# Strip 1's loads behind strip 0's, eight warming matmuls, and strip 1's layer 0 in later slots

## The chip, the core and the metric

One core of one Trainium2 chip runs the kernel. The metric is the device time of one execution in microseconds (us), as the median of several runs. Engine names: PE is TensorE, DVE is VectorE, ACT is ScalarE, POOL is GpSimd (PoolE), SP is SyncE, which here only issues DMAs.

## The reference

A recommendation tower. For each of 512 rows, 32 embeddings of 32 values are gathered from 32 tables; two layers of pairwise products follow (a compressed interaction network), are summed over the 32 values, joined with 16 dense values, and go through three dense layers.

```python
e = jnp.stack([tbl_0[ids[:, 0]], ..., tbl_31[ids[:, 31]]], axis=1)      # (512, 32, 32)

def _cin_forward(inputs, filters):
    x0 = inputs
    prev = inputs
    outs = []
    for W in filters:                                   # (1, 1024, 128), (1, 4096, 128)
        z = jnp.einsum('bhd,bmd->bhmd', x0, prev)
        b, h, m, d = z.shape
        z = z.reshape(b, h * m, d)
        cur = jnp.einsum('bpd,pn->bnd', z, W[0])
        cur = jax.nn.relu(cur)
        prev = cur
        outs.append(cur)
    result = jnp.concatenate(outs, axis=1)
    return jnp.sum(result, axis=-1)

h = jnp.concatenate([z, dense_ctx], axis=1)
h = jnp.maximum(h @ W_top1 + b_top1, 0.0)
h = jnp.maximum(h @ W_top2 + b_top2, 0.0)
y = h @ W_top3
```

## The kernel before

The 512 rows are 8 tiles of 64. A tile's 32 embedding values are 4 strips of 8, so a strip is 512 columns (64 rows x 8 values) and there are 32 strips. The five engines run separate programs that are written out by hand and meet only through semaphores.

**Getting x.** POOL gathers a tile with 16 indirect DMAs (`gather`), PE transposes it (`turn_x`), ACT copies the result to SBUF (`copy_x`, into xt), and SP stores it to a scratch tensor x_rows in HBM (`store_x`). From there each strip is loaded with rows shifted and repeated: `load_shift(a)` (L295) issues four loads x_four of 64 KB, four loads x_shift of 256 KB (`load_near`, L286) and three far loads x_shift of 64 KB (L308). Two buffers take turns. For strip 0 the work is split: SP issues the four big loads (L346) and ACT the x_four and the far ones (L462, L466), as soon as the strip's own stores have landed. SP goes on to `load_shift(1)` at L347, with no wait but that for the stores of the tile.

**Layer 0** of a strip (`layer1` and `layer1_far` in the code, L634 and L640). ACT copies x_four to the PSUM bank ps_four (`copy_four`); DVE makes three products z (`product`, L494: the first and the third 128x1024, the second 96x512) once the shift loads have landed; ACT and DVE split the far part into a high and a low half (`far_high`, `far_low`); PE multiplies the four tiles of z (L638) and the far part (L642) into ps0; ACT and DVE take the result as a high and a low part, cur0_hi (`take_cur0`, L379) and cur0_lo (L521), and DVE adds it up (acc0).

**Layer 1** of a strip is 32 quads on PE. A quad is three matmuls of 128x512 (L648 to L650: high by low, high by high, low by high). 16 of them go to act_sums, two PSUM banks that ACT empties with four scalings each (`scale_quad`, L405) into scaled; POOL adds those up for each half strip, five adds to `part` (`add_pair`, L246). The other 16 go to vec_sums, four banks that DVE takes in a chain of multiply-adds which starts from part (`chain_quads`, L565).

**The order.** `step(a)` stands in the programs of PE, ACT and DVE. PE's has 16 slots: in slot s of step a it runs the quad for DVE of that place (none in step -1) and the quads for ACT up to `ahead(unit)` (L208), which is 10 to 13 units ahead. In certain slots it also runs strip a+2's layer 0, `TILE_SLOTS` and `FAR_SLOT`; ACT does `far_high`, `copy_four` and `take_cur0` in fixed slots of its own. So strip 1's layer 0 lies in step -1, among the ten quads for ACT that run ahead of the first quad for DVE. In step -1 the first quad comes in slot 6, and one in each slot after.

```python
TILE_SLOTS = (7, 8, 10, 11)
FAR_SLOT = 13
FAR_HIGH_SLOT = 7
FOUR_SLOT = 11
FIRST_FOUR_SLOT = 6
```

**Warming.** Between the transposes and strip 0's layer 0, PE runs `WARMING` matmuls whose result no one reads (L713), into a bank of vec_sums.

Of the kernel before, what the change touches and what calls it, by code (L numbers as in the profile page):

```python
# [55 lines left out]
LEAD = 13  # L56
FIRST_LEAD = 10
LEAD_STEP = 4
WARMING = 5
FAR_ROWS = 3 * FIELDS  # L60
ACT_BANKS = 2
VEC_BANKS = 4
# [7 lines left out]
TILE_SLOTS = (7, 8, 10, 11)  # L70
FAR_SLOT = 13
TURN_SLOT = 3
FAR_HIGH_SLOT = 7
XS_SLOTS = (1, 5, 9, 15)
FOUR_SLOT = 11
FIRST_FOUR_SLOT = 6
DMA = 16


def build_cin_tower(nc: bass.Bass, dense_t, ids, bases, table, w_top1, b_top1, w_top2, b_top2, w_top3,  # L80
# [3 lines left out]
    STRIPS = TILES * PER_TILE  # L84
# [9 lines left out]
    with ExitStack() as ctx:  # L94
# [6 lines left out]
        def sem(name):  # L101
            return ctx.enter_context(nc.semaphore(name))
# [74 lines left out]
        shift_in = [sem(f"shift_in{s}") for s in range(2)]  # L177
# [25 lines left out]
        SHIFT_DMAS = SHIFTS // ST + FAR_ROWS // FIELDS  # L203
# [4 lines left out]
        def ahead(unit):  # L208

            if unit < 0:  # L210
                return max(0, unit + 1 + FIRST_LEAD)
            return min(UNITS, unit + 1 + min(LEAD, FIRST_LEAD + (unit + 1) // LEAD_STEP))
# [13 lines left out]
        def turned_in(a):  # L226

            t, k = divmod(a + PER_TILE - 1, PER_TILE)
            return t if k == 0 and 0 < t < TILES else None
# [46 lines left out]
        def _(sp):  # L276
# [9 lines left out]
            def load_near(a):  # L286
                at = x_rows[a, 0:1, :]
                for sq in range(SHIFTS // ST):
                    rows = slice(sq * FIELDS, (sq + 1) * FIELDS)
                    sp.dma_start(x_shift[rows, a % 2, 1:].rearrange("p t c -> p (t c)"),  # L290
                                 bass.AP(at.tensor, at.offset + ST * sq * COLS,
                                         [[COLS, FIELDS], [1, ST * COLS]]),
                                 ).then_inc(shift_in[a % 2], DMA)

            def load_shift(a):  # L295
                t, s = a // PER_TILE, a % 2
                sp.wait_ge(x_stored, (t + 1) * STORE_DMAS * DMA)
                if a >= 2:
                    sp.wait_ge(z_ready, PIECES * (a - 1))
                at = x_rows[a, 0:1, :]  # L300
                for sq in range(SHIFTS // ST):
                    rows = slice(sq * FIELDS, (sq + 1) * FIELDS)
                    sp.dma_start(x_four[rows, s], bass.AP(at.tensor, at.offset, [[COLS, FIELDS], [1, COLS]]),
                                 ).then_inc(four_in[s], DMA)
                load_near(a)
                for copy in range(FAR_ROWS // FIELDS):
                    rows = slice(copy * FIELDS, (copy + 1) * FIELDS)
                    sp.dma_start(x_shift[rows, s, FAR],  # L308
                                 bass.AP(at.tensor, at.offset + SHIFTS * COLS, [[COLS, FIELDS], [1, COLS]]),
                                 ).then_inc(shift_in[s], DMA)  # L310
# [33 lines left out]
            store_x(0, 1, PER_TILE, x_stored, HALVES)  # L344
            sp.wait_ge(first_stored, STORE_DMAS * DMA)
            load_near(0)  # L346
            load_shift(1)  # L347
            for a in range(2, STRIPS):

                turn = turned_in(a - 3)  # L350
# [11 lines left out]
        def _(act):  # L362
# [18 lines left out]
            def take_xs(t, part):  # L381

                d2, f2 = divmod(part, FOLD)
                if part == 0:
                    act.wait_ge(gathered[t], JOINED * DMA)
                    if t >= 2:
                        act.wait_ge(chained, 2 * STTS * PER_TILE * (t - 1))
                        act.wait_ge(act_scaled, 2 * HALF * PER_TILE * (t - 1))
                dims = emb[f2 * ROWS:(f2 + 1) * ROWS, t].rearrange("p f (e two k) -> p f e two k", two=FOLD, k=PER_TILE)
                nc.scalar.copy(xs[d2 * ROWS:(d2 + 1) * ROWS, t % 2, f2 * JOINED:(f2 + 1) * JOINED],  # L390
                               dims[:, :, :, d2, :]).then_inc(xs_ready, 1)

            def scale_quad(j):

                c, e, q = place(j)
                p = j // HALF
                act.wait_ge(act_sums_ready, j + 1)
                if j % (2 * HALF * PER_TILE) == 0:
                    act.wait_ge(xs_ready, XS_PARTS * (c // PER_TILE + 1))
                if j == HALF:  # L400
                    act.wait_ge(w1_ready, W1_PARTS)
                if j % HALF == 0 and p >= 2:
                    act.wait_ge(part_added, POOL_STEPS * (p - 1))
                for i in range(QUAD):
                    last = nc.scalar.activation(scaled[:, p % 2, q, e % 2, i * MAPS:(i + 1) * MAPS],  # L405
                                                act_sums[:, j % ACT_BANKS, i * MAPS:(i + 1) * MAPS], ACT.Copy,
                                                scale=factor(c, QUAD * q + i, e))
                last.then_inc(act_scaled, 1)
# [7 lines left out]
            def far_high(a):  # L416

                if a >= 1:
                    act.wait_ge(l0_done, a)

                act.wait_ge(z_ready, PIECES * a + 2)
                nc.scalar.copy(far[:], far_whole).then_inc(far_hi_ready, 1)

            def step(a):
                turn = turned_in(a)
                for slot in range(SLOTS):
                    unit = SLOTS * a + slot
                    for j in range(ahead(unit - 1), ahead(unit)):
                        scale_quad(j)
                    if slot in XS_SLOTS and (a + 2) % PER_TILE == 0 and 0 < a + 2 < STRIPS:  # L430
                        take_xs((a + 2) // PER_TILE, XS_SLOTS.index(slot))
                    if slot == TURN_SLOT and turn is not None:
                        copy_x(turn)
                    if slot == FAR_HIGH_SLOT and a + 2 < STRIPS:
                        far_high(a + 2)
                    if a == -1 and slot == FIRST_FOUR_SLOT:
                        copy_four(1)
                    if slot == FOUR_SLOT and a + 3 < STRIPS:
                        copy_four(a + 3)
                    if slot == FAR_SLOT and a + 2 < STRIPS:  # L440
                        take_cur0(a + 2)


# [181 lines left out]
        def _(pe):  # L625
# [8 lines left out]
            def layer1(a, t):  # L634
                pe.wait_ge(z_ready, PIECES * a + (1, 1, 3, 3)[t])
                if t == 0 and a >= 1:
                    pe.wait_ge(acc0_done, a)
                nc.tensor.matmul(ps0[:], w0[:, t, :], z[:, 1 + t, :], start=(t == 0), stop=False)  # L638

            def layer1_far(a):  # L640
                pe.wait_ge(far_ready, a + 1)
                nc.tensor.matmul(ps0[:], w0_far[:], far[:], start=False, stop=True).then_inc(l0_done, 1)  # L642
# [30 lines left out]
            def step(a):  # L673
                turn = turned_in(a)
                for slot in range(SLOTS):
                    unit = SLOTS * a + slot
                    if unit >= 0:
                        quad_for_vec(unit)
                    for j in range(ahead(unit - 1), ahead(unit)):
                        quad_for_act(j)  # L680
                    if a + 2 < STRIPS:
                        if slot == TURN_SLOT and turn is not None:
                            pe.wait_ge(acc0_done, a + 2)
                            turn_x(turn)
                        if slot in TILE_SLOTS:
                            if slot == TILE_SLOTS[0] and turn is not None:
                                pe.wait_ge(x_copied, turn + 2)
                            layer1(a + 2, TILE_SLOTS.index(slot))
                        if slot == FAR_SLOT:
                            layer1_far(a + 2)  # L690
                    if a == STRIPS - 1 and slot in (7, 9, 11):
                        m = (slot - 7) // 2
                        if m == 0:
                            pe.wait_ge(top_in, TOP_DMAS * DMA)
                            pe.wait_ge(pooled0_ready, TILES)
                            pe.wait_ge(acc0_done, STRIPS)
                        if m < ACT_BANKS:
                            pe.wait_ge(act_scaled, UNITS - ACT_BANKS + m + 1)
                        top_early(m)
# [11 lines left out]
            pe.wait_ge(first_stored, STORE_DMAS * DMA)  # L711
            for n in range(WARMING):
                nc.tensor.matmul(vec_sums[:, 0, :], ident[:], w0[:].rearrange("p t n -> p (t n)"), start=True, stop=True)  # L713
# [70 lines left out]
```

## Time and profile before

| | us |
|---|---|
| median of 3 runs | 899.31 |
| lowest and highest | 898.93 and 899.45 |
| the profiled execution, device time | 902.83 |
| the profiled execution, span | 901.0 |
| PE busy | 861.1 (96%) |
| DVE busy | 752.1 (83%) |
| POOL busy | 723.0 (80%) |
| ACT busy | 658.2 (73%) |

The span is the time from the first to the last instruction of one execution, taken by the hardware profiler; all rows below are of that execution and count from its start. A busy share is an average over the whole span. PE's records of one matmul can overlap the next, so the start to start distance is the pace. A float32 matmul (L638, L713) has two records. The granted clock, PEclk, is the share of TensorE's full clock that the chip granted.

### The profile page before, as it was taken

Reading aid. Unit: us, or ns where it says so; the run is one execution under the profiler, and the core shown is the slowest. Engines: PE = TensorE matmul, PEld = TensorE weight load, DVE = VectorE, ACT = ScalarE, POOL = GpSimd, SP = SyncE. Lnnn points to the kernel's source line nnn. Section 1 sums busy time; section 2 is a strip of 40 time slices with the busy share of each in tenths; the row PEclk is TensorE's granted clock in tenths of the full one; section 3 lists DMA queues with packets and bytes.
Section 4 is the critical chain, followed back from the end, with each engine's and each line's share of the span. In section 5 each row is a group of like instructions: output and inputs, shape, how many; then the busy total and the mean of one; then the engine's idle time right before and its main releaser. Section 6 shows DMA issues by size and latency. Waiting matters only on the chain.

```text
span 901.0 us, 13302 instructions
## 1 busy us (share of the span) xinstructions
PE 861.1 (96%) x3462; PEld 648.7 (72%) x3462; DVE 752.1 (83%) x2296; ACT 658.2 (73%) x2199; POOL 723.0 (80%) x452
## 2 busy tenths in 40 slices
PE   0589999999999999999999999999999999999998
PEld 0247777777777777777777777777777777777863
DVE  0328899888999999888998989888988989889882
ACT  2167788777877788777877777777887778777832
POOL 6749998888888888888888888888877777777750
PEclk9899999999999999999999999999999999999999
DMA  7850432206320342306230243306320152200000
GB/s 186 189 112 4 112 81 46 59 4 155 71 70 4 78 92 58 71 3 156 69 71 3 51 107 71 71 4 146 79 57 13 23 129 68 68 1 1 1 1 0
DMA packets 41329, 58.32 MB, mean 65 GB/s; under 512 B 22052, under 2 KB 29572, under 8 KB 37157
## 3 DMA queue, kind: packets, MB, share of 16 engines
q1 hardware_dynamic: 36677, 54.88, 26.3%
q0 software_dynamic: 4096, 2.11, 1.8%
q10 hardware_dynamic: 480, 0.49, 0.2%
q8 instruction: 27, 0.44, 0.2%
q14 instruction: 49, 0.40, 0.1%
HBM read 54.29 MB, written 3.15 MB: 64 GB/s over the span
## 4 chain that ended last, share of the span: by engine, by line
PE 94%; POOL 2%; DMA 1%; DVE 1%; issue 1%; ACT 1%; ACTq 0%; SPq 0%
PE vec_sums L648 13%; PE vec_sums L649 13%; PE act_sums L648 13%; PE vec_sums L650 13%; PE act_sums L650 13%; PE act_sums L649 13%; PE ps L638 13%; POOL emb L241 2%; DMA x_shift<-x_rows 1%; PE ps L642 1%; PE vec_sums L737 1%; DVE cur L565 1%; PE act_sums L732 0%; PE ps L631 0%; ACT scaled L405 0%
## 5 line engine op out<-in xcount | busy, mean ns | idle before, releaser
L405 ACT ACTIVATE scaled<-act_sums,xs 128x128 f32<-128x128 f32 x2048 | 585.0, 370 | 172.9 <-PE act_sums L650 172.3
L565 DVE SCALAR_TENSOR_TENSOR cur<-vec_sums,xs,cur 128x128 f32<-128x128 f32 x1920 | 522.5, 340 | 36.4 <-PE vec_sums L650 35.0
L253 POOL TENSOR_TENSOR scaled<-scaled 128x1024 f32<-128x1024 f32 x192 | 461.3, 2403 | 101.5 <-ACT scaled L405 95.3
L648 PE MATMUL vec_sums<-w_lo,cur_hi 128*128 128x512 f32 x512 | 250.9, 490 | 0.4 <-DVE cur L565 0.4
L648 PE MATMUL act_sums<-w_lo,cur_hi 128*128 128x512 f32 x512 | 202.0, 394 | 1.9 <-DVE cur_lo L521 1.5
L649 PE MATMUL vec_sums<-w_hi,cur_hi 128*128 128x512 f32 x512 | 200.2, 391 | 0.0
L650 PE MATMUL vec_sums<-w_hi,cur_lo 128*128 128x512 f32 x512 | 200.1, 391 | 0.0
L650 PE MATMUL act_sums<-w_hi,cur_lo 128*128 128x512 f32 x512 | 200.1, 391 | 0.0
L649 PE MATMUL act_sums<-w_hi,cur_hi 128*128 128x512 f32 x512 | 199.7, 390 | 0.0
L241 POOL DMA_INDIRECT emb<-table,ids_sb x128 | 123.8, 967 | 34.3 <-issue 24.8
L638 PE MATMUL ps<-z,w 128*128 128x512 f32 x256 | 134.6, 610 | 7.3 <-DVE z L508 7.3
L648 PEld LDWEIGHTS vec_sums<-w_lo,cur_hi 128*128 128x128 f32 x512 | 96.3, 188 | 46.1 <-DVE cur L565 16.5
L649 PEld LDWEIGHTS vec_sums<-w_hi,cur_hi 128*128 128x128 f32 x512 | 96.3, 188 | 44.5 <-issue 29.6
L648 PEld LDWEIGHTS act_sums<-w_lo,cur_hi 128*128 128x128 f32 x512 | 96.4, 188 | 26.6 <-ACT scaled L405 2.9
L649 PEld LDWEIGHTS act_sums<-w_hi,cur_hi 128*128 128x128 f32 x512 | 96.2, 188 | 21.6 <-issue 1.1
L650 PEld LDWEIGHTS vec_sums<-w_hi,cur_lo 128*128 128x128 f32 x512 | 96.1, 188 | 21.4
L650 PEld LDWEIGHTS act_sums<-w_hi,cur_lo 128*128 128x128 f32 x512 | 96.3, 188 | 20.1
L256 POOL TENSOR_TENSOR scaled<-scaled 128x512 f32<-128x512 f32 x64 | 90.5, 1414 | 5.0
L508 DVE TENSOR_TENSOR z<-x_shift,ps_four 128x1024 f32<-128x1024 f32 x64 | 77.3, 1207 | 10.9 <-DMA x_shift<-x_rows 8.6
L565 DVE SCALAR_TENSOR_TENSOR cur<-vec_sums,xs,part 128x128 f32<-128x128 f32 x128 | 41.2, 342 | 32.0 <-PE vec_sums L650 28.0
L638 PEld LDWEIGHTS ps<-z,w 128*128 128x128 f32 x256 | 49.6, 194 | 22.0 <-DVE z L508 8.6
L261 POOL TENSOR_TENSOR part<-scaled 128x256 f32<-128x256 f32 x64 | 47.2, 737 | 5.0
(65 smaller groups left out, 310.4 us busy)
## 6 DMA issues: line engine op xcount, KB each, us to landing
x_shift<-x_rows SPq DMA_DIRECT2D x128, 256.0 KB, 4.8
x_four<-x_rows SPq DMA_DIRECT2D x124, 64.0 KB, 2.9
x_shift<-x_rows SPq DMA_DIRECT2D x93, 64.0 KB, 5.1
x_rows<-xt SPq DMA_DIRECT2D x21, 128.0 KB, 2.2
emb<-table,ids_sb POOLq DMA_INDIRECT x128, 2.4
scaled<-w SPq DMA_DIRECT2D x4, 512.0 KB, 6.4
wt<-W_top SPq DMA_DIRECT2D x2, 512.0 KB
x_rows<-xt SPq DMA_DIRECT2D x3, 96.0 KB, 2.1
```

The costliest lines, as they stand in the source:

```text
L241: nc.gpsimd.indirect_dma_start(out=emb[:, t, f, :], out_offset=None, in_=table, in_offset=bass.IndirectOffsetOnAxis(ap=ids_sb[:, t, f:f + ...
L253: nc.gpsimd.tensor_tensor(total, total, halves[:, n], ALU.add).then_inc(part_added, 1)
L256: nc.gpsimd.tensor_tensor(total[:, :, 0:2 * MAPS], total[:, :, 0:2 * MAPS], total[:, :, 2 * MAPS:4 * MAPS], ALU.add).then_inc(part_added, 1)
L261: nc.gpsimd.tensor_tensor(part[:, p % 2], four[:, :, 0], four[:, :, 1], ALU.add).then_inc(part_added, 1)
L405: last = nc.scalar.activation(scaled[:, p % 2, q, e % 2, i * MAPS:(i + 1) * MAPS], act_sums[:, j % ACT_BANKS, i * MAPS:(i + 1) * MAPS], AC ...
L508: nc.vector.tensor_tensor(z[:, tiles], x_shift[:, s, tiles], ps_four[:].unsqueeze(1).to_broadcast([P, ST // 2, COLS]), ALU.mult).then_inc( ...
L565: nc.vector.scalar_tensor_tensor(out=cur1[:, c % 2, e, :], in0=vec_sums[:, unit % VEC_BANKS, i * MAPS:(i + 1) * MAPS], scalar=factor(c, QU ...
L638: nc.tensor.matmul(ps0[:], w0[:, t, :], z[:, 1 + t, :], start=(t == 0), stop=False)
L642: nc.tensor.matmul(ps0[:], w0_far[:], far[:], start=False, stop=True).then_inc(l0_done, 1)
L648: nc.tensor.matmul(bank, hi, w1_lo[:, maps], start=True, stop=False)
L649: nc.tensor.matmul(bank, hi, w1_hi[:, maps], start=False, stop=False)
L650: return nc.tensor.matmul(bank, lo, w1_hi[:, maps], start=False, stop=True)
```

## The change

Four things. SP waits for all seven loads that count on strip 0's semaphore `shift_in[0]` (the four big ones of its own and the three far ones of ACT) before it issues strip 1's loads. Eight warming matmuls run, not five. In step -1 alone, strip 1's four z matmuls stand in slots 11 to 14 and its far matmul in 15. ACT's steps for it follow: `copy_four(1)` in slot 8, `far_high(1)` in slot 12, `take_cur0(1)` in slot 15. (`take_cur0` in the diff's last hunk on ACT carries the far slot.) The step numbers of all later strips are as they were.

```diff
-WARMING = 5
+WARMING = 8
+FIRST_TILE_SLOTS = (11, 12, 13, 14)
+FIRST_FAR_SLOT = 15
+FIRST_FAR_HIGH_SLOT = 12
...
-FIRST_FOUR_SLOT = 6
+FIRST_FOUR_SLOT = 8
...
             load_near(0)
+            sp.wait_ge(shift_in[0], SHIFT_DMAS * DMA)
             load_shift(1)
...
-                    if slot == FAR_HIGH_SLOT and a + 2 < STRIPS:
+                    if slot == (FAR_HIGH_SLOT if a >= 0 else FIRST_FAR_HIGH_SLOT) and a + 2 < STRIPS:
                         far_high(a + 2)
...
-                    if slot == FAR_SLOT and a + 2 < STRIPS:
+                    if slot == (FAR_SLOT if a >= 0 else FIRST_FAR_SLOT) and a + 2 < STRIPS:
                         take_cur0(a + 2)
...
-                        if slot in TILE_SLOTS:
-                            if slot == TILE_SLOTS[0] and turn is not None:
+                        tile_slots = TILE_SLOTS if a >= 0 else FIRST_TILE_SLOTS
+                        if slot in tile_slots:
+                            if slot == tile_slots[0] and turn is not None:
                                 pe.wait_ge(x_copied, turn + 2)
-                            layer1(a + 2, TILE_SLOTS.index(slot))
-                        if slot == FAR_SLOT:
+                            layer1(a + 2, tile_slots.index(slot))
+                        if slot == (FAR_SLOT if a >= 0 else FIRST_FAR_SLOT):
                             layer1_far(a + 2)
```

On PE, from strip 0's far matmul on, before (a quad is the three matmuls w_lo,cur_hi to w_hi,cur_lo; ps<-z,w is a matmul of layer 0):

```order
L642 MATMUL ps<-far,w_far 128x512
L648 MATMUL act_sums<-w_lo,cur_hi 128x512
L649 MATMUL act_sums<-w_hi,cur_hi 128x512
L650 MATMUL act_sums<-w_hi,cur_lo 128x512
L648 MATMUL act_sums<-w_lo,cur_hi 128x512
L649 MATMUL act_sums<-w_hi,cur_hi 128x512
L650 MATMUL act_sums<-w_hi,cur_lo 128x512
L638 MATMUL ps<-z,w 128x512
L648 MATMUL act_sums<-w_lo,cur_hi 128x512
```

The same engine now, from the sixth quad to the end of strip 1's second z matmul:

```order
L652 MATMUL act_sums<-w_lo,cur_hi 128x512
L653 MATMUL act_sums<-w_hi,cur_hi 128x512
L654 MATMUL act_sums<-w_hi,cur_lo 128x512
L642 MATMUL ps<-z,w 128x512
L652 MATMUL act_sums<-w_lo,cur_hi 128x512
L653 MATMUL act_sums<-w_hi,cur_hi 128x512
L654 MATMUL act_sums<-w_hi,cur_lo 128x512
L642 MATMUL ps<-z,w 128x512
```

Strip 1's first z matmul stood behind two quads and stands behind six; then a z matmul and a quad take turns, and the far matmul comes behind the tenth quad, just ahead of the first quad for DVE.

On ACT, from strip 0's cur_hi on, before (four scalings of act_sums are one quad; ps_four<-x_four is `copy_four`, far<-z is `far_high`):

```order
L379 ACTIVATE cur_hi<-ps 128x512 [waits l0_done]
L405 ACTIVATE scaled<-act_sums,xs 128x128 [waits xs_ready,act_sums_ready]
L405 ACTIVATE scaled<-act_sums,xs 128x128 x3
L414 COPY ps_four<-x_four 128x512 [waits z_ready,four_in1]
L405 ACTIVATE scaled<-act_sums,xs 128x128 [waits act_sums_ready]
L405 ACTIVATE scaled<-act_sums,xs 128x128 x3
L422 CAST far<-z 96x512 [waits z_ready,l0_done]
```

And now, from the end of the third quad's scalings to strip 1's far_high:

```order
L409 ACTIVATE scaled<-act_sums,xs 128x128 x3
L418 COPY ps_four<-x_four 128x512 [waits z_ready,four_in1]
L409 ACTIVATE scaled<-act_sums,xs 128x128 [waits act_sums_ready]
L409 ACTIVATE scaled<-act_sums,xs 128x128 x3
L409 ACTIVATE scaled<-act_sums,xs 128x128 [waits act_sums_ready]
L409 ACTIVATE scaled<-act_sums,xs 128x128 x3
L409 ACTIVATE scaled<-act_sums,xs 128x128 [waits act_sums_ready]
L409 ACTIVATE scaled<-act_sums,xs 128x128 x3
L418 COPY ps_four<-x_four 128x512 [waits z_ready,four_in0]
L409 ACTIVATE scaled<-act_sums,xs 128x128 [waits act_sums_ready]
L409 ACTIVATE scaled<-act_sums,xs 128x128 x3
L426 CAST far<-z 96x512 [waits z_ready,l0_done]
```

The copy for strip 1 moved from behind the first quad to behind the third, and the far copy, which was behind the second, comes after the seventh. The copy for strip 2 keeps its slot behind the sixth.

## Rows read from the trace of the kernel before

**Rows 1.** The page: the span.
```profile
span 901.0 us, 13302 instructions
```

**Rows 2.** Busy time by stretch: stretch, length, each engine's busy us, PEclk, DMA share, GB/s.
```profile
68.00:880.00 812.00, 811.27 (x3336) 623.72 (x3335) 732.60 (x2268) 627.90 (x2124) 679.19 (x409) 1.00 0.26 58
...
885.40:888.70 3.30, 3.30 (x5) 1.35 (x4) 0.00 (x0) 1.17 (x2) 0.00 (x0) 0.51 0.00 0
```

**Rows 3.** The chain that ended last, 30 to 59 us: start, us, what.
```profile
30.44 7.64 DMA x_shift<-x_rows
38.10 1.23 DVE z L508
...
39.38 6.75 PE ps L638 x8
46.13 0.24 PE ps L642
...
48.31 2.24 issue
...
57.54 0.86 PE ps L638 x2
58.41 0.23 PE act_sums L648
```

**Rows 4.** Busy time by stretch, from 28 to 55.9 us.
```profile
28.00:38.00 10.00, 6.38 (x10) 2.40 (x10) 1.47 (x2) 0.80 (x2) 7.76 (x8) 1.00 0.99 239
32.00:38.80 6.80, 2.38 (x6) 0.76 (x4) 0.70 (x1) 0.59 (x1) 5.28 (x6) 0.99 1.06 268
38.90:45.60 6.70, 6.22 (x9) 2.61 (x9) 2.83 (x4) 0.62 (x1) 4.96 (x6) 0.50 1.04 231
45.70:52.40 6.70, 2.86 (x11) 1.41 (x10) 3.13 (x5) 3.29 (x10) 1.88 (x2) 1.00 0.64 130
52.60:55.90 3.30, 3.30 (x7) 1.72 (x6) 1.58 (x2) 1.62 (x5) 0.00 (x0) 0.52 0.24 60
```

**Rows 5.** Timeline, SP's and ACT's DMA issues of strips 0, 1, 3; a stretch's busy time.
```profile
27.71 0.33 ACTq L462 DMA_DIRECT2D x_four<-x_rows  x1
...
29.49 1.44 ACTq L466 DMA_DIRECT2D x_shift<-x_rows  x3
30.14 1.91 SPq L303 DMA_DIRECT2D x_four<-x_rows  x4
...
53.58 1.70 SPq L303 DMA_DIRECT2D x_four<-x_rows  x4
57.17 1.35 SPq L308 DMA_DIRECT2D x_shift<-x_rows  x3
...
62.00:63.00 1.00, 0.94 (x4) 0.45 (x4) 0.00 (x0) 1.00 (x5) 1.00 (x1) 1.00 0.01 2
```

**Rows 6.** Timeline, 27 to 70 us: start, us, engine, line, operation, [idle before <-releaser].
```profile
27.83 6.55 PE L713 MATMUL vec_sums<-w,ident 128*128 128x512 f32 x10 [1.78 <-DMA x_rows<-xt]
39.84 1.21 DVE L508 TENSOR_TENSOR z<-x_shift,ps_four 128x1024 f32<-128x1024 f32 x1
47.86 0.47 PE L648 MATMUL act_sums<-w_lo,cur_hi 128*128 128x512 f32 x1 [1.50 <-DVE cur_lo L521]
48.84 1.14 ACT L405 ACTIVATE scaled<-act_sums,xs 128x128 f32<-128x128 f32 x4 [1.84 <-PE act_sums L650]
49.85 0.61 ACT L414 COPY ps_four<-x_four 128x512 f32<-128x512 f32 x1
52.46 0.62 ACT L422 CAST far<-z 96x512 fp32r<-96x512 f32 x1 [0.93 <-DVE z L504]
58.12 7.46 POOL L253 TENSOR_TENSOR scaled<-scaled 128x1024 f32<-128x1024 f32 x3 [10.23 <-ACT scaled L405]
63.73 0.40 PE L648 MATMUL vec_sums<-w_lo,cur_hi 128*128 128x512 f32 x1
...
67.92 0.61 DVE L565 SCALAR_TENSOR_TENSOR cur<-vec_sums,xs,part 128x128 f32<-128x128 f32 x2 [3.23 <-POOL part L261]
```

## The prediction, before the changed kernel had run

> **What bounds the kernel now.** I read the page first, then the busy time over long stretches, then the chain of waits over the first 70 us, and last the timeline around each link of it. All times are from the start of one execution whose span is 901.0 us [rows 1]. It took 902.8 us by the device clock, 3.5 above the median of the runs, 899.3; I work out a difference and take it off the median.
>
> From 68 to 880 us TensorE (PE) is busy 811.3 of 812 us [rows 2]. So nothing in the middle can be won or lost except PE's own work, which the change leaves alone, and whatever makes PE reach its steady stream earlier ends the kernel earlier by as much. The change touches only the stretch from 27.8 us to about 70. There the reader should see this chain [rows 3]: strip 0's last load, issued at 30.44, lands at 38.10; VectorE (DVE) makes the products z; PE runs strip 0's layer 0 from 39.38 for 6.75 us, four matmuls at 1.7 each, where the same matmul takes 0.86 at 57.54; then ScalarE (ACT) and DVE split the result and the first quad starts at 47.86 [rows 6]. Then comes a hole: two quads, nothing for 2.24 us, a slow restart [rows 3], and the first quad for VectorE (a matmul into vec_sums) only at 63.73 [rows 6].
>
> The clock explains half of it [rows 4]: 1.00 from 32 to 38.8 us, 0.50 from 38.9 to 45.6, 1.00 again to 52.4, 0.52 from 52.6 to 55.9. These are the two levels 2.4 and 1.2 GHz. Before the first fall PE had been idle from 34.38, the end of the five warming matmuls [rows 6], for 5.0 us; before the second it worked 2.86 of 6.7 us.
>
> **Warming.** Three more matmuls of 512 columns at 0.86 [rows 3] end the warming at 34.38 + 2.57 = 36.95. They cost nothing as long as strip 0's products come later. They leave the banks and the rest untouched.
>
> **SP's wait.** Strip 1's loads used to follow at once, from 30.14 [rows 5]. Now they wait until strip 0's seven have landed. Behind the wait stand strip 1's eleven loads and every later store and load on SP. What strip 0 gains is shown by no row; I bound it. From 28 to 38 us the engines moved 239 GB/s for 10 us, 2.39 MB [rows 4]. Strip 0 is four loads of 256 KB and seven of 64, 1.51 MB; the stores of x still running take some 0.2, eight gathers 0.13. That leaves 0.55 MB of strip 1, which at 239 GB/s is 2.3 us, if all of it had been served in front of strip 0's last byte. The other end is 0, if none was (nothing excludes it, since SP's four big loads for strip 0 stood ahead of strip 1's). I take 1.05, near the middle, for other rows give it too: strip 3's loads, the same bytes with nothing beside them, are issued from 53.58 and the engines are idle (0.01) from 62 [rows 5], 8.4 us later. Strip 0's are issued from 27.71 on ACT and, four in the 1.9 us before 30.14, from 28.2 on SP, so their last byte should come at 36.1 to 36.6, and its landing some tenths later: 37.05.
>
> One rule bears on this by itself. The Trainium skill (DMA: Bandwidth & Descriptors, Queues, rings and completion order) says that each DMA engine takes turns between the queues that have work and serves one queue in its order, so that only ACT's loads meet strip 1's. By that rule the gain would be nearer 0.5 and the sum 0.5 smaller; no row here separates the two.
>
> z then starts at 37.05, and the first matmul of layer 0 1.28 later, as before (38.10 to 39.38), at 38.33. That is 1.4 us after the warming ends instead of 5.0, so I take the clock to stay full. Four matmuls are 3.43, the far one 0.23 [rows 3]. DVE's third product ends 2.95 after the first starts [rows 6], at 40.0, and the third matmul wants it at 40.05; far is ready at 40.7, wanted at 41.76. From the end of the far matmul to the first quad it was 47.86 - 46.37 = 1.49. So the first quad starts at 38.33 + 3.66 + 1.49 = 43.48, **4.4 us earlier** (1.05 by the loads, 3.3 by the clock).
>
> **Strip 1's layer 0 later.** Count from the first quad's start, S. Prices [rows 3, 6]: a quad 3 x 0.23 = 0.69 on PE, its four scalings on ACT start 0.98 after it and take 1.14, copy_four 0.61, far_high 0.62, a PoolE add 2.49. Quad i waits for ACT to be done with quad i-2. Before, ACT ran copy_four after its first quad, and PE's next work, the first matmul on strip 1's z, stood ahead of quad 2; hence the hole, since z was started only when the hole ended, at 50.55 or S + 2.69. Now:
> - ACT scales quads 0, 1, 2 at 0.98, 2.12, 3.25, copies ps_four 4.38 to 4.99, scales 3, 4, 5 to 8.38, copies ps_four for strip 2 until 9.0, scales 6 to 10.14, copies far to 10.76, scales 7, 8 to 13.03, then 9 to 14.5, then takes cur0_hi to 15.1.
> - DVE's z runs from 5.05 to 8.1, so it is ready before PE asks.
> - PE: quads 2 to 5 start at 2.2, 3.33, 4.46, 6.2; the z matmuls at 6.9, 8.45, 10.0, 11.55 with quads 6, 7, 8 between them and 9 behind; far at 13.1; the first quad for VectorE at **13.33**. Before it was 63.73 - 47.86 = 15.87.
> - PoolE adds from 6.2, 8.7 and 12.0 (the last one waits for quad 7's scaling, 11.9), and gives the first part at 16.6. DVE's chain starts at 16.75; before, 67.92 - 47.86 = 20.06. cur0_lo and the sum, at 15.1 to 16.4, fit ahead. The fifth quad for VectorE, which needs the chain's first eight, starts at 19.7.
> PE gains 2.5 at the first quad for VectorE; I take **2.4**, as small waits on ACT may remain. The bounds are 0 and 5.3: the 15.87 hold only 10 quads, four z matmuls and a far one, 10.6 at full clock. The moved copy_four for strip 2 now waits in ACT's order for z of strip 1, 8.1, but comes at 8.38. No DMA is issued by these steps. The copies and the split have PE's quads as cover; if that cover went, each would cost its 0.6.
>
> **Cover for the later loads.** Strip 1's eleven loads now start at 37.1 and, at strip 3's pace, land by 46.3. z of strip 1 wants them at S + 5.0 = 48.5. So 2.2 us of slack stand where there were 6. Strip 2's follow on SP at 42.4, to land by 53; their z is wanted at S + 19, 62. ACT's queue carries no later load.
>
> **Sum.** 4.4 + 2.4 = 6.8 us: 901.0 becomes 894.2, and the median **892.5**. 0.2% of the time, what a measurement of this kernel can tell, is 1.8 us.
>
> **Rivals.**
> - *The clock falls once all the same* (25%). For it: PE still idles 1.4 us before layer 0, 1.5 behind it, and some 0.5 a quad after S, where it waits for ACT, and gaps stood ahead of the second fall too [rows 4]. A slow stretch like that one, 3.3 us of dense work at 0.52, costs half of it, 1.7. **894.2**. The Trainium skill (TensorE: Matmul & The Clock Gate, What's actually happening) says that the gate's phase runs free of the kernel's start, so that the same kernel gets different numbers of slow matmuls. By that rule the runs would scatter by up to this 1.7; the three runs shown lie within 0.5 us, which speaks against it here. The tail has such a stretch too, 885.4 to 888.7 [rows 2]; a shift may free it or not, and that is in the range.
> - *Strip 0 lands no sooner* (12%): SP's wait does nothing for it. z at 38.10, the matmuls at 39.38, an idle gap of 2.4 us, in which the clock falls as before. Then only the second gain is left, 2.4: **896.9**.
> - *Strip 1 lands late* (6%): the wait removed comes back as one on its loads. From a landing at 48.5 on each us costs one; 2 us late is **894.5**. Against: it needs the loads to take over 11.4 us where strip 3's took 9.2.
> - *Slower* (4%): PE never gets back to full clock before VectorE's first quad. Thin work for ACT's pace keeps it at 0.5, where a quad takes 1.28 and a z matmul 1.71: 10 x 1.28 + 4 x 1.71 + 0.43 = 20.1 us from S instead of 15.87, 4.2 lost, while layer 0 at half clock leaves only 1.05 gained by the loads: **902.5**. It decides at 0.5 granted from 38.9 us to 63. Against: at 0.5 the quads are slower than ACT's 1.14, so PE is busy throughout, and after such a stretch the clock rose (55.9).
>
> **Numbers.** The forecast itself has 50%; 3% is for what I do not see. The range reaches down to 890.9 (the tail's slow stretch gone, 1.65) and up to 896.9 (the loads no sooner, or clock lost twice with the loads' lower end, 892.5 + 3.4 + 1.05). Forecast, first three rivals all lie below 897.5, 93%; I give 0.91 to faster, since the second can lose the tail's 1.65 as well; 0.05 same; 0.04 slower.
>
> **What the profile after would show.** Warming ends at 36.95 and PE waits some 1.4 us; DVE's first z at 37.05; layer 0's matmuls at 0.86 each; the first quad at 43.5; no hole after two quads; ps_four copied after three quads; the first quad for VectorE at 56.8; PE gapless after. Wrong would be: z of strip 0 at 38 (loads), 1.7 us matmuls anywhere after 38.3 (clock), DVE waiting for DMA x_shift at 48 (strip 1), or a first gap of PE beyond 70 us.

## The result, and the profile after

The changed kernel took 894.7 us (median of 6 runs, 894.2 to 896.0) where the kernel before, with six runs by then, took 899.1 (897.2 to 900.1). The ratio is 0.9937, 95% interval 0.992 to 0.9954: 4.4 us faster, where 6.8 were forecast. A later series with more runs of both gave 0.9942, 0.9921 to 0.9963, and 4.5 us. The kernels of this document ran in four series, series 2 to 4 each on another chip, and the kernel before was not equally fast in all of them: its means are 899.0, 900.9, 900.3 and 899.8 us. Series 1 is this first result, and the later one is series 4. So a variant is compared with the runs of before in its own series.

This is the page of the profiled execution after. It took 894.5 us by the device clock, close to the median, which the one before (902.8) was not:

```profile
span 892.7 us, 13315 instructions
PE 857.3 (96%) x3468; PEld 647.4 (73%) x3468; DVE 750.6 (84%) x2296; ACT 658.2 (74%) x2199; POOL 722.9 (81%) x452
```

Its busy time by stretch, the same stretches as in [rows 4] and [rows 2] (of the last three columns the first is the granted clock, the second the DMA share):

```profile
32.00:38.80 6.80, 5.99 (x13) 2.27 (x11) 1.20 (x2) 0.59 (x1) 5.06 (x6) 1.00 0.71 162
38.90:45.60 6.70, 5.20 (x15) 2.57 (x15) 3.62 (x5) 1.52 (x4) 5.17 (x6) 1.00 0.92 204
45.70:52.40 6.70, 5.29 (x19) 2.92 (x18) 2.95 (x3) 6.67 (x25) 4.40 (x4) 1.00 1.04 230
52.60:55.90 3.30, 3.30 (x12) 2.06 (x11) 1.25 (x1) 2.88 (x11) 2.75 (x3) 1.00 0.79 194
...
885.40:888.70 3.30, 3.30 (x9) 1.19 (x8) 0.00 (x0) 0.69 (x1) 0.00 (x0) 1.00 0.00 0
```

The clock is full in all of them. Three of them held 0.50 to 0.52 before, the last one in the tail, which the change does not touch. The chain that ended last, to set beside [rows 3]:

```profile
31.29 6.29 DMA x_shift<-x_rows
37.60 1.23 DVE z L512
38.88 3.71 PE ps L642 x8
42.59 0.24 PE ps L646
42.85 0.61 ACT cur_hi L383
43.48 0.70 DVE cur_lo L525
...
51.20 0.86 PE ps L642 x2
```

And its timeline, beside [rows 6]:

```profile
25.74 0.46 PE L635 MATMUL act_sums<-ident,emb 128*128 128x128 f32 x1 [25.74 <-DMA emb<-table,ids_sb]
28.68 9.32 PE L718 MATMUL vec_sums<-w,ident 128*128 128x512 f32 x16 [1.84 <-DMA x_rows<-xt]
44.32 0.47 PE L652 MATMUL act_sums<-w_lo,cur_hi 128*128 128x512 f32 x1 [1.50 <-DVE cur_lo L525]
48.50 0.61 ACT L418 COPY ps_four<-x_four 128x512 f32<-128x512 f32 x1
49.20 1.22 DVE L512 TENSOR_TENSOR z<-x_shift,ps_four 128x1024 f32<-128x1024 f32 x1 [4.43 <-issue]
50.23 0.50 PE L652 MATMUL act_sums<-w_lo,cur_hi 128*128 128x512 f32 x1 [0.59 <-ACT scaled L409]
51.03 1.02 PE L642 MATMUL ps<-z,w 128*128 128x512 f32 x2
57.48 0.40 PE L652 MATMUL vec_sums<-w_lo,cur_hi 128*128 128x512 f32 x1
60.32 0.60 DVE L569 SCALAR_TENSOR_TENSOR cur<-vec_sums,xs,part 128x128 f32<-128x128 f32 x2
```

This execution's transposes began 0.8 us later than before (25.74 against 24.95), so compare distances. About half of that is one gather, the sixth, which took 1.33 us to issue instead of 0.94:

```profile
9.89 0.94 POOL L241 DMA_INDIRECT emb<-table,ids_sb  x1 [0.30 <-issue]
...
10.25 1.33 POOL L244 DMA_INDIRECT emb<-table,ids_sb  x1 [0.30 <-issue]
```

The first line is of before, the second of after. The other profile of the changed kernel and those of its variants with an earlier slot and with ten warming matmuls have it too (1.35 to 1.42), the nine others do not (at most 1.16). Why is open; it costs those kernels some 0.4 us.

Strip 0's last load takes 6.29 us to land, not 7.64. Layer 0 takes 3.71 us instead of 6.75. From the transposes to the first quad it is 18.58 us, before 22.91, which is 4.33 less (forecast 4.4). From the first quad to the first quad for VectorE it is 57.48 - 44.32 = 13.16, forecast 13.33, before 15.87; to DVE's chain 16.0, forecast 16.75, before 20.06. And from there to strip 2's first z matmul it is 0.4 less than before (13.03 before, 12.63 after), which the forecast did not count:

```profile
76.76 1.02 PE L638 MATMUL ps<-z,w 128*128 128x512 f32 x2
...
70.11 1.02 PE L642 MATMUL ps<-z,w 128*128 128x512 f32 x2
```

The first line is again of before, the second of after. The two spans differ by 8.3 us, and these pieces add up to it: 4.33 + 2.71 + 0.40, the slow stretch in the tail that is gone (1.65), less the later transposes (0.79). The work moved as the diff says, and each piece on PE is within 0.3 us of its place in the forecast. The gain between these two executions is larger than the gain between the medians.

### The profile page after: what moved, and what is told of

Same layout as the page of the kernel before. It is cut to its first block, busy times and chain, and to the rows that moved or that the text cites. A ratio compares the mean times of both kernels' runs of the same rounds, so it can differ in the third digit from the quotient of the medians.

```text
span 892.7 us, 13315 instructions
## 1 busy us (share of the span) xinstructions
PE 857.3 (96%) x3468; PEld 647.4 (73%) x3468; DVE 750.6 (84%) x2296; ACT 658.2 (74%) x2199; POOL 722.9 (81%) x452
## 4 chain that ended last, share of the span: by engine, by line
PE 94%; POOL 2%; DMA 1%; DVE 1%; ACT 1%; issue 1%; ACTq 0%; SPq 0%
PE vec_sums L652 13%; PE vec_sums L653 13%; PE act_sums L652 13%; PE vec_sums L654 13%; PE act_sums L654 13%; PE act_sums L653 13%; PE ps L642 12%; POOL emb L244 2%; PE ps L646 1%; PE vec_sums L742 1%; DMA x_shift<-x_rows 1%; DVE cur L569 1%; ACT scaled L409 0%; PE ps L635 0%; DMA emb<-table,ids_sb 0%
## 5 line engine op out<-in xcount | busy, mean ns | idle before, releaser
L642 PE MATMUL ps<-z,w 128*128 128x512 f32 x256 | 130.4, 592 | 0.9 <-DVE z L512 0.9
```

## The experiments

All variants start from the changed kernel or the one before; what is not named is as in that kernel. First the kernel before by itself, and each of the three parts alone.

**The kernel before once more.** No edit.

> The kernel before, unchanged, for its clock. Theory A (the phase of TensorE's clock differs between executions): its profile shows slow stretches at other places than 38.9 to 45.6, 52.6 to 55.9 and 885.4 to 888.7 us, or fewer of them, and a span 1.5 to 3.5 us under 901.0; the timed runs spread over 2 us or more around 899. Theory B (the clock falls at the same places every time, and the 3.5 us between the profiled execution and the median came from elsewhere): the same three stretches, a span near 901.

Its 12 runs went from 897.9 to 903.6, the 35 runs of before beside them from 895.7 to 903.3. The profiled one took 899.5:

```profile
32.00:38.80 6.80, 2.80 (x6) 0.91 (x4) 0.85 (x1) 0.59 (x1) 5.27 (x6) 1.00 1.07 236
40.00:43.20 3.20, 3.20 (x6) 1.20 (x5) 1.58 (x2) 0.42 (x1) 2.29 (x4) 0.52 0.99 195
...
50.30:53.50 3.20, 3.18 (x6) 1.91 (x7) 2.38 (x3) 0.62 (x1) 0.00 (x0) 0.52 0.16 42
...
870.00:890.00 20.00, 18.54 (x61) 10.03 (x61) 9.96 (x32) 3.33 (x5) 0.00 (x0) 1.00 0.00 0
```

The slow stretches are at other places, and there are half as many slow microseconds: theory A. Layer 0 took 5.40 us here, not 6.75, and the tail had no slow stretch. Each run also lists its mean granted clock, and that orders the runs. The medians of the 88 runs of before that list it, by clock: 902.7 us at 0.992 (27 runs), 901.4 at 0.994 (14), 899.5 at 0.996 (31), 898.1 at 0.998 (15), 895.7 at 1.000 (1). The changed kernel: 895.9 at 0.998 (5 runs), 894.6 at 1.000 (8).

The profile on which the prediction rests was at 0.992. It had four stretches of some 3.3 us at half clock, two of them joined in 38.9 to 45.6; this one, at 0.996, had two. A step of 0.002 in the mean clock is one such stretch.

So I put one straight line through all runs of all kernels: a level for each kernel at full clock, and one price for a step of 0.002. The price is 1.58 us, and what remains is 0.4 us a run (one standard deviation). The levels are an estimate from this line; for the kernel before only one run had full clock. The table has every kernel of the study by it. The runs of before in series 1 list no clock and are not in it.

| kernel | series | runs | mean us | under before in its series | level at full clock | mean steps of 0.002 lost |
|---|---|---|---|---|---|---|
| before | 2 | 47 | 900.9 | | 896.4 | 2.8 |
| before | 3 | 23 | 900.3 | | 896.4 | 2.5 |
| before | 4 | 18 | 899.8 | | 896.4 | 2.1 |
| the wait alone | 2 | 12 | 899.4 | 1.5 | 896.0 | 2.2 |
| eight warming alone | 2 | 12 | 899.0 | 1.9 | 896.5 | 1.6 |
| the slots alone | 2 | 12 | 897.5 | 3.3 | 894.8 | 1.75 |
| changed, without the wait | 3 | 6 | 895.8 | 4.5 | 895.0 | 0.5 |
| changed, five warming | 3 | 12 | 896.1 | 4.2 | 894.25 | 1.2 |
| changed, old slots | 3 | 12 | 898.5 | 1.8 | 896.3 | 1.4 |
| **changed** | 1 | 6 | 894.9 | 4.1 | 894.5 | 0.3 |
| **changed** | 4 | 7 | 895.3 | 4.5 | 894.5 | 0.4 |
| changed, a slot earlier | 4 | 6 | 894.1 | 5.7 | 894.1 | 0 |
| changed, ten warming | 4 | 6 | 894.9 | 4.9 | 894.9 | 0 |
| before, idle time filled | 4 | 12 | 897.2 | 2.5 | 896.7 | 0.3 |

The differences between levels hardly depend on the series: with an offset for each series in the line they move by 0.1 us. The steps do depend on it, as the three rows of before show, so steps are best compared within a series.

**The wait alone.**

```diff
+            sp.wait_ge(shift_in[0], SHIFT_DMAS * DMA)
             load_shift(1)
```

> SP's wait alone; five warming matmuls and the old slots. Theory A (the wait brings strip 0's products about 1.2 us earlier, the idle time ahead of layer 0 stays over 3 us, and the clock falls): from the transposes to the first z 1.2 us less than before, layer 0 at 1.7 us a matmul for most of it, 1.2 us faster in all. Theory B (the shorter idle time already keeps the clock): layer 0 in 3.7 us instead of 6.75, 4 us faster. Theory C (the wait buys nothing or costs): within 0.3 us of before or slower.

Ratio to before 0.9986, 0.9969 to 1.0004. Strip 0's first z came 11.96 us after the transposes began, 13.15 in the profile before; at equal clock that is worth 0.4 us. In its profile layer 0 ran at full clock, while five of its 12 runs had 0.994. The gain of 1.5 us in its series is near theory A's 1.2, but only 0.4 of it is there at equal clock; layer 0 in 3.71 us is as in theory B. How much the shorter idle time saves depends on the execution. It also brought a wait that was not there, DVE's on strip 1's loads:

```profile
47.05 1.22 DVE L512 TENSOR_TENSOR z<-x_shift,ps_four 128x1024 f32<-128x1024 f32 x1 [3.00 <-DMA x_shift<-x_rows]
```

That z stood 2.7 us behind the first quad before and stands 3.4 us behind it here (first quad at 43.61): the old slots ask for strip 1 when it has not landed.

**Eight warming matmuls alone.** `WARMING = 8`, nothing else.

> Eight warming matmuls alone; SP does not wait, the old slots. Theory A (the clock is worth what the profile of before showed, and an idle time of 2.4 us no longer makes it fall): layer 0 in 3.7 us instead of 6.75, 3.0 us faster. Theory B (most executions of before did not lose that much to the clock): under 1.5 us faster by the medians, whatever the profile shows. Theory C (2.4 us of idling are too much): no gain.

Ratio 0.9985, 0.9969 to 1.0002. At full clock it gains nothing (896.5 against 896.4); it loses 1.2 steps less than before in its series, and that is its gain of 1.9 us by the means. In its profile layer 0 took 3.71 us, as in theory A, and the clock fell later, after the hole behind the second quad, and once more in the tail:

```profile
38.70:42.50 3.80, 3.78 (x9) 1.55 (x9) 2.37 (x3) 0.62 (x1) 2.89 (x4) 1.00 0.99 214
...
48.80:52.00 3.20, 3.20 (x8) 1.85 (x6) 1.68 (x2) 1.56 (x5) 0.00 (x0) 0.50 0.46 108
```

The size lies between the theories: 2.35 us by the medians and 1.4 by the ratio, where A said 3.0 and B under 1.5.

**The later slots alone.** `FIRST_TILE_SLOTS`, the two far slots and `FIRST_FOUR_SLOT = 8`.

> Strip 1's layer 0 in the later slots alone; SP does not wait, five warming matmuls. Theory A: no hole after two quads, the first quad for VectorE 13.2 us after the first quad instead of 15.9, 2.5 us faster, strip 0 as before. Theory B (the hole's cost was mostly the clock's second fall, which not every execution has): 1 us faster or less by the medians.

Ratio 0.9961, 0.9941 to 0.9982, the largest of the three and the only one of them clear of 1. From the first quad to the first quad for VectorE it is 13.18 us. The gain is 1.65 us at equal clock and 1.1 steps of clock, together 3.3 us in its series (3.4 by the medians). That is more than theory A's 2.5, although about half of it is clock, as theory B had it. In its profile the clock fell ahead of layer 0 and stayed up behind it, where both profiles of before fell a second time; it fell once more in the tail:

```profile
38.60:45.20 6.60, 6.09 (x9) 2.54 (x9) 2.86 (x4) 0.62 (x1) 5.08 (x6) 0.51 1.05 232
45.50:60.00 14.50, 11.60 (x39) 6.61 (x38) 5.46 (x6) 11.68 (x40) 7.89 (x5) 1.00 0.50 115
```

Then each part was taken away from the changed kernel.

**Without the wait.**

```diff
-            sp.wait_ge(shift_in[0], SHIFT_DMAS * DMA)
             load_shift(1)
```

> The changed kernel without SP's wait. If the wait is worth 1.2 us by earlier loads: 1.2 us slower than the changed kernel (895.9 where that gives 894.7), z of strip 0 1.2 us later, the idle time ahead of layer 0 2.2 us and the clock still full. If the wait also decides the clock: 3 us or more slower than the changed kernel. If it is worth nothing: the same.

Ratio to before 0.9955, 0.994 to 0.997. In its series it is 4.5 us under before, as much as the changed kernel in series 4; at equal clock it is 0.5 over the changed kernel, not the 1.2 of the first expectation. The timeline of PE and two stretches:

```profile
27.79 9.87 PE L717 MATMUL vec_sums<-w,ident 128*128 128x512 f32 x16 [1.76 <-DMA x_rows<-xt]
39.73 5.40 PE L641 MATMUL ps<-z,w 128*128 128x512 f32 x8 [2.08 <-DVE z L511]
```

```profile
32.00:38.80 6.80, 5.66 (x12) 2.19 (x10) 0.34 (x1) 0.59 (x1) 5.28 (x6) 1.00 1.07 258
40.50:43.70 3.20, 3.20 (x6) 1.21 (x5) 1.59 (x2) 0.43 (x1) 2.43 (x3) 0.52 1.01 202
```

PE idles 2.08 us after eight warming matmuls, where the changed kernel idled 0.89, and in this execution half clock followed: 1.7 us were lost in layer 0. The gap alone does not decide it, though. In the kernel with a slot earlier, below, a longer gap was followed by full clock. That the wait helps the clock is therefore likely, not shown.

**Five warming matmuls.** `WARMING = 5` in the changed kernel.

> The changed kernel with five warming matmuls. If the three added ones keep the clock up: layer 0 takes 6.7 us instead of 3.7, 3 us slower than the changed kernel (897.7 where that gives 894.7). If the shorter wait for strip 0 alone keeps it up: the same as the changed kernel, within 0.5 us.

Ratio 0.9957, 0.9942 to 0.9973. The runs split: four at full clock (894.1), four at 0.998, two at 0.996, two at 0.994 (899.0). So the runs at full clock fit the second statement and those at 0.994 lose more than the first said. In its profile layer 0 took 5.40 us behind an idle gap of 4.01, one slow stretch and not two. It loses 0.7 steps more than the kernel without the wait, of the same series, and the changed kernel in other series loses 0.8 less. At full clock the level is even 0.3 lower than the changed kernel's; its profile does not have the long sixth gather, which could be worth that much.

**The old slots.** `FIRST_TILE_SLOTS = (7, 8, 10, 11)`, far 13, far_high 7, copy_four 6 in the changed kernel.

> The changed kernel with the old slots (strip 1's z matmuls behind two quads). If the later slots are worth 2.4 us by themselves: the hole is back, 2.4 us slower than the changed kernel. If they matter more since SP's wait makes strip 1's loads late for the old slots: VectorE waits for x_shift there, and it is 3 to 5 us slower. If they matter little: within 1 us.

Ratio 0.9981, 0.9968 to 0.9994. It is 1.8 us under before in its series, where the changed kernel is 4.5 under in its own: the slots are worth 2.7 as the last part to be added (3.4 by the means of the two kernels as they are), 1.8 of it at equal clock. The size is near the first statement, and the wait of the second is there. The waits between 43 and 60 us:

```profile
PE ps L642 <- DVE z L512: 2.9, 1, 2.9
...
DVE z L512 <- DMA x_shift<-x_rows: 2.8, 1, 2.8
```

With the old slots the wait on SP costs most of what it gains: at full clock the wait with eight warming matmuls gives 896.3, and neither of them 896.4.

**The changed kernel again.** No edit.

> The changed kernel, unchanged, in more runs beside more runs of the kernel before. Theory A (most of the gain is slow clock stretches that no longer happen; so far the kernel before had a mean clock of 0.9945 in 68 runs and the changed one 0.9993 in 6, and a step of 0.002 goes with 1.8 us): the mean clock over 0.998, the median about 894.8, 5.5 to 6 us under the kernel before in the same call. Theory B (the first six runs were lucky in the clock): more runs at 0.996 and less, a median of 896 or more.

Median 895.3 in 7 runs, mean clock 0.9991, 18 runs of before beside them at 899.8. The clock is as in theory A, so the first six runs were not lucky. The difference is 4.5 us and not 5.5 to 6, since the kernel before lost fewer steps here (2.1) than in series 2. (The expectation counts 68 runs of before; it was 70.) The profiled execution had its only slow stretch in the tail:

```profile
32.00:56.00 24.00, 19.52 (x55) 9.79 (x54) 9.08 (x10) 11.96 (x38) 17.55 (x17) 1.00 0.85 195
...
879.40:882.60 3.20, 3.20 (x5) 1.28 (x4) 0.00 (x0) 1.38 (x2) 0.00 (x0) 0.51 0.00 0
```

**One slot earlier.**

```diff
-FIRST_TILE_SLOTS = (11, 12, 13, 14)
-FIRST_FAR_SLOT = 15
-FIRST_FAR_HIGH_SLOT = 12
+FIRST_TILE_SLOTS = (10, 11, 12, 13)
+FIRST_FAR_SLOT = 14
+FIRST_FAR_HIGH_SLOT = 11
...
-FIRST_FOUR_SLOT = 8
+FIRST_FOUR_SLOT = 7
```

> The changed kernel with every step of strip 1's layer 0 one slot earlier (copy_four after two quads' scalings, the z matmuls after five quads, the far one after nine). Strip 1's loads land 3.7 us after the first quad's start and its z would then start 3.7 to 3.9 us after it. If the ACT pace bounds this piece: the first quad for VectorE 12.6 to 13.2 us after the first quad, up to 0.5 us faster than the changed kernel. If the loads bound it: VectorE waits for x_shift and it is the same or slower.

The fastest of the study: 894.05, 893.6 to 894.6, ratio to before 0.9929, 0.9906 to 0.9952. All six runs had full clock; against the changed kernel's eight such runs (894.6) it is 0.5 us less. The first quad for VectorE comes 12.7 us after the first quad. The first statement holds: it gained. But DVE now waits for the loads as well, until 3.7 us after the first quad, so a still earlier slot has little left to gain at this place; none was tried:

```profile
39.30 3.71 PE L642 MATMUL ps<-z,w 128*128 128x512 f32 x8 [2.33 <-DVE z L512]
44.74 0.47 PE L652 MATMUL act_sums<-w_lo,cur_hi 128*128 128x512 f32 x1 [1.50 <-DVE cur_lo L525]
...
48.47 1.22 DVE L512 TENSOR_TENSOR z<-x_shift,ps_four 128x1024 f32<-128x1024 f32 x1 [3.27 <-DMA x_shift<-x_rows]
```

The first line also shows PE idle for 2.33 us ahead of layer 0, which then ran at full clock.

**Ten warming matmuls.** `WARMING = 10` in the changed kernel.

> The changed kernel with ten warming matmuls. They end at about 39.6 in the changed profile's time, where strip 0's first z is ready at 38.9. At full clock 0.7 us of delay to all that follows, so 0.7 us slower at equal clock; if the changed kernel still loses the clock now and then ahead of layer 0, some of it comes back in the mean clock (0.9993 so far, so at most 0.3 us).

894.8, ratio 0.994, 0.9916 to 0.9963, all six at full clock. It is 0.3 us over the eight runs of the changed kernel at full clock, less than the 0.7 expected, and 0.4 under it in the mean of the series. The ten matmuls ended at 38.36 and not at 39.6, so PE still waited for z and nothing was delayed in this execution:

```profile
28.14 10.22 PE L718 MATMUL vec_sums<-w,ident 128*128 128x512 f32 x20 [1.77 <-DMA x_rows<-xt]
39.19 3.71 PE L642 MATMUL ps<-z,w 128*128 128x512 f32 x8 [0.82 <-DVE z L512]
```

**The kernel before with its idle time filled.** No wait and the old slots.

```diff
-WARMING = 5
+WARMING = 11
...
+                        if a == -1 and slot == TILE_SLOTS[0]:
+                            for n in range(3):
+                                nc.tensor.matmul(vec_sums[:, 0, :], ident[:], w0[:].rearrange("p t n -> p (t n)"), start=True, stop=True)
                         if slot in TILE_SLOTS:
```

> The kernel before (no wait on SP, the old slots) with eleven warming matmuls and three more in the hole behind the second quad; their results are read by no one. It takes no load, no z and no quad earlier. Theory A (the clock alone carries most of the gain): the mean clock 0.998 or more, and 3 to 4 us faster than the kernel before. Theory B (earlier loads and the moved steps carry it): no more than 1 us faster.

897.0 in 12 runs, ratio 0.9972, 0.9957 to 0.9987. Its mean clock is 0.9993, where the runs of before beside it had 0.9959 and the changed kernel 0.9991. The same stretches now have full clock:

```profile
32.00:38.80 6.80, 6.80 (x17) 3.07 (x16) 0.78 (x1) 0.59 (x1) 5.28 (x6) 1.00 1.08 252
38.90:45.60 6.70, 5.20 (x15) 2.30 (x14) 4.04 (x6) 1.22 (x2) 4.87 (x7) 1.00 1.05 208
45.70:52.40 6.70, 6.70 (x22) 3.69 (x22) 3.63 (x4) 4.72 (x16) 1.66 (x2) 1.00 0.90 188
```

Not one load, z or quad was planned earlier, and it is 2.5 us under before by the means of its series and 2.8 by the medians, short of the 3 to 4 of theory A and far over the 1 of theory B. That is the share of the clock, shown by itself. At full clock it stands where before does, 896.7 against 896.4.

It also gives the old slots' times at full clock:

```profile
44.74 0.47 PE L648 MATMUL act_sums<-w_lo,cur_hi 128*128 128x512 f32 x1 [1.50 <-DVE cur_lo L521]
...
58.96 0.40 PE L648 MATMUL vec_sums<-w_lo,cur_hi 128*128 128x512 f32 x1
```

These are 14.22 us from the first quad to the first quad for VectorE, where the profile before had 15.87 and the new slots have 13.2.

**PE's idle time ahead of layer 0 in all thirteen profiles.** Layer 0's four tiles took 3.7 us at full clock, 5.40 with one slow stretch and 6.6 to 6.75 with two.

| idle ahead of layer 0, us | profiles | layer 0, us |
|---|---|---|
| 0 to 1.90 | 6 | 3.7 in all |
| 2.08 | without the wait | 5.40 |
| 2.33 | a slot earlier | 3.71 |
| 3.17 | the wait alone | 3.71 |
| 4.01 and 4.43 | five warming, before once more | 5.40 |
| 5.00 and 5.02 | before, the slots alone | 6.75 and 6.64 |

A short gap kept the clock each time and a long one lost it each time; between 2 and 3.2 us it went either way.

## Why the prediction was right or wrong

The direction, the kind of cause (idle time, and slow clock behind it) and the range were right. The size was too large by 2.4 us against the medians of series 1 and by 2.3 against series 4.

- **The step that failed** is the price of the clock, most of all the 3.3 us in layer 0. The prediction worked out 6.8 us on one execution at 0.992 and took them off the median, and it set aside a varying clock since "the three runs shown lie within 0.5 us". The 88 runs of before span 895.7 to 903.6 us and lose 2.1 to 2.8 steps on average; that execution lost four. The forecast holds 3.3 us of clock in layer 0, and 1.65 more in the slots (15.87 against 14.22 at full clock), about 5 in all. Measured in series 4, where both kernels ran side by side, it is 2.1 steps less 0.4, at 1.58: 2.6 us. In series 2 the kernel before lost 0.8 steps more; there it would be 3.8, if the changed kernel lost as few, but it did not run in it.
- **The first quad 4.4 us earlier** is that same error in the prediction's own sum (1.05 by the loads, 3.3 by the clock). Between the two profiles it is 4.33. In the mean the wait and the eight matmuls, with the old slots, gave 1.8 us. On top of the new slots they gave 1.1 to 2.4, by the gains over before in each series (3.3 and 4.5) and by the plain means (897.5 and 895.1). The Trainium skill (TensorE: Matmul & The Clock Gate, What's actually happening) says that the gate's phase runs free of the kernel's start. The traces agree: the transposes began at 24.95 and 24.85 us in the two profiles of before, and slow stretches held 38.9 to 45.6 and 52.6 to 55.9 in one, 40.0 to 43.2 and 50.3 to 53.5 in the other. The prediction cited this rule and set it aside.
- **Strip 0's loads**, forecast 1.05: the first z stands 12.3 us after the transposes in the seven profiles with the wait and 13.1 in the six without, 0.8 less. In time it is 0.2 to 0.5 us at equal clock, from four pairs of kernels with and without it. Why not all of the 0.8 comes through to the end is not settled. With the old slots the new wait on strip 1's loads takes some of it back, and single profiles differ by 0.8 to 1.1 us within each group.
- **Warming**, forecast free: 0.1 to 0.3 us dearer at equal clock in four pairs, inside the scatter. Its gain is 0.7 to 1.3 steps of clock.
- **The later slots**, forecast 2.4: 1.5 to 1.8 at equal clock and one step of clock, about 3.2. This term was too small. Part of what is missing is the 0.4 us behind the first quad for VectorE, where the forecast stopped counting. The times within the piece were within 0.2 us on PE, and DVE's chain started 0.75 earlier than forecast.
- **The parts do not add up.** Alone, in series 2, they give 1.5, 1.9 and 3.3 us, 6.7 together; all at once gave 4.5 in series 4. At full clock they add up (0.4, -0.1 and 1.65 against 1.9). The clock does not: 0.7, 1.2 and 1.1 steps are 3.0, more than the kernel before lost in either series (2.8 and 2.1). How much of this is overlap between the parts and how much the series is not separated.
- **Strip 1's landing**: forecast at S + 2.8, it came at S + 3.7 (its z waits for it there in the kernel with earlier slots). The slack was 1.2 us, not 2.2; enough. With the old slots it was not, so the wait and the slots belong together, which the prediction did not say.
- **The rivals.** "The clock falls once all the same" named 894.2 us, and the measured 894.7 and 895.3 are nearer to that than to 892.5. That is luck: a fall happened in 5 of 13 runs, and the one that a profile shows lies at 879 us in the tail, not before VectorE's first quad. "Strip 0 lands no sooner", "strip 1 lands late" and "slower" did not occur. A tail without its slow stretch was held for a chance in the range. The first profile after has such a tail, but so has one of the two profiles of before, and the second profile after has not; no effect of the change on it is seen.

In one sum: 1.9 us at full clock (896.4 to 894.5) and 2.6 us of clock make the 4.5 of series 4.

## What to carry to other kernels

Before pricing a stretch at half clock, look at how the profiled run stands among the timed ones. Here it was 3.5 us over the median, and the price of the clock worked out from it was about 5 us where series 4 gave 2.6. Compare a variant with runs of the old kernel on the same chip in the same series: the old kernel's mean differed by 1.1 us between two series of many runs, which is a quarter of the gain. Idle time of TensorE near the start can cost twice, once as idle time and once as slow matmuls behind it. So work whose results no one reads can pay if it ends before the next real input comes; but a work order without holes keeps the clock for nothing. Gains of clock, measured one by one, need not add up. A wait that gives one load the engines delays the next one: move the next one's consumer in the same edit.

## What the runs showed of the hardware

The number of slow microseconds of one program differs from execution to execution on the same chip: 47 runs of the kernel before in series 2 had mean clocks from 0.992 to 1.000 and took 895.7 to 903.6 us, each 0.002 costing 1.58 us. Filling two idle stretches ahead of its steady state, and nothing else, took its mean clock from 0.9959 to 0.9993. Idle time alone does not tell whether TensorE keeps its clock: layer 0 ran at full clock behind gaps of 2.33 and 3.17 us, and lost it behind one of 2.08.
